# Norm products and all key sums on GpSimd, and a new order of VectorE's work, in a one-layer language model tower

**Trace summary.** The page is one execution under the profiler, slowest core; times in us unless marked ns, Lnnn a source line. Parts: engine busy times, 40 slices in busy tenths (PEclk is TensorE's granted clock), DMA queues, the critical chain, the costliest instruction groups (busy, mean ns, idle before and its releaser), DMA issues. The chain is left out here.

```text
span 973.7 us, 16725 instructions
## 1 busy us (share of the span) xinstructions
PE 848.2 (87%) x6064; PEld 495.6 (51%) x6064; DVE 595.2 (61%) x838; ACT 488.1 (50%) x749; POOL 672.2 (69%) x399
## 2 busy tenths in 40 slices
PE   0689999999997899899998999999989988427996
PEld 0245445555564455455644455556445543427996
DVE  1565667766657777665577777655677751134664
ACT  1345665554545665444457654444456524015664
POOL 3638768887777578689955777887666758233675
PEclk9889999999999899999999999999999999757999
DMA  4200101100010111001000000011000000263331
GB/s 164 70 1 2 34 23 44 29 13 12 13 28 16 26 31 29 9 15 46 24 2 12 23 12 2 23 45 24 5 19 12 12 13 23 74 263 85 92 90 34
DMA packets 48634, 36.44 MB, mean 37 GB/s; under 512 B 32043, under 2 KB 39591, under 8 KB 48560
## 3 DMA queue, kind: packets, MB, share of 16 engines
q1 hardware_dynamic: 43728, 22.83, 9.0%
q0 software_dynamic: 4832, 12.63, 4.1%
HBM read 27.00 MB, written 8.10 MB: 36 GB/s over the span
## 5 line engine op out<-in xcount | busy, mean ns | idle before, releaser
L585 POOL TENSOR_TENSOR psum_keys<-psum_keys,probs 128x1024 f32<-128x1024 f32 x192 | 466.3, 2429 | 197.3 <-ACT probs L610 182.2
L693 DVE TENSOR_REDUCE mx<-max_scores 128x2 f32<-128x1024 f32 x252 | 308.0, 1222 | 205.4 <-PE max_scores L851 202.9
L610 ACT ACTIVATE probs<-scores 128x1024 f32<-128x1024 f32 x256 | 249.5, 1025 | 225.4 <-PE scores L834 223.3
L864 PE MATMUL values<-probs,v 128*64 128x512 f32 x1024 | 251.3, 613 | 0.0
L851 PE MATMUL max_scores<-k_hi,q_for_max 64*128 64x512 f32 x504 | 118.8, 465 | 44.5 <-DVE mx L693 35.1
L864 PEld LDWEIGHTS values<-probs,v 128*64 128x64 f32 x1024 | 71.8, 141 | 120.1 <-issue 112.6
L851 PEld LDWEIGHTS max_scores<-k_hi,q_for_max 64*128 64x128 f32 x504 | 49.4, 188 | 157.4 <-issue 95.7
L834 PE MATMUL scores<-max_rows,ones_rows 64*128 64x512 f32 x512 | 103.5, 395 | 0.0
L832 PE MATMUL scores<-q_hi,k_lo 64*128 64x512 f32 x512 | 102.8, 393 | 0.0
L830 PE MATMUL scores<-q_lo,k_hi 64*128 64x512 f32 x512 | 102.8, 393 | 0.0
L828 PE MATMUL scores<-q_hi,k_hi 64*128 64x512 f32 x512 | 102.6, 393 | 0.0
(11 more groups left out here) (162 smaller groups left out, 946.3 us busy)
## 6 DMA issues: line engine op xcount, KB each, us to landing
den<-den_inverse_rows SPq DMA_DIRECT2D x64, 128.0 KB, 3.0
xs<-sorted_rows SPq DMA_DIRECT2D x39, 129.0 KB, 2.0
expert_weights<-experts SPq DMA_DIRECT2D x8, 578.0 KB, 7.4
sorted_rows<-pad_row_s SPq DMA_DIRECT2D x9, 129.0 KB
max_rows<-neg_max SPq DMA_DIRECT2D x64, 2.0 KB, 2.0
den_by_query<-den SPq DMA_DIRECT2D x64, 2.0 KB
den_inverse_rows<-den_by_query SPq DMA_DIRECT2D x64, 2.0 KB
out<-row_out,row_id POOLq DMA_INDIRECT x39
```

Of the source, the lines that this page charges most:

```text
L585: nc.gpsimd.tensor_tensor(ps[half][:], ps[half][:], pr[:, g % RING, :], ALU.add).then_inc(key_sums, 1)
L610: nc.scalar.activation(pr[:, g % RING, :], s_ps[g % 2][:], ACT.Exp, scale=SCALE).then_inc(exp_done, 1)
L693: nc.vector.tensor_reduce(mx2[:, t, :, kt], max_tile(STEPS * u + 2 * t + kt), AX.X, ALU.max).then_inc(red_done, 1)
L864: last = nc.tensor.matmul(o_ps[r, :], vb[p][:, kt, r], pr[:, g % RING, cols(a)], start=(kt == 0), stop=(kt == TPB - 1))
```

**Timings so far.**

- time, median of 3 runs: 979.55 us (972.38 to 982.26)
- the profiled execution: 975.4 us, its span 973.7 us
- busy, TensorE / its loads: 848.2 (87%) / 495.6 (51%) us
- busy, VectorE / ScalarE / GpSimd: 595.2 (61%) / 488.1 (50%) / 672.2 (69%) us
- mean granted TensorE clock: 0.951 of full speed
- attention stage, first to last exponential: 56.4 to 817.8 us

**Reference program.**

```
h = conv_w rows of token t-1, t, t+1, summed
n = layernorm(h);  q, k, v, t = split(n @ W_qkv)
out1 = softmax(q k^T / 8) v          out2 = D t,  D[i,j] ~ exp(-|i-j|/e), rows normed
h = h + concat(out1, out2) @ W_out + b_out
n = layernorm(h);  e = argmax(n @ Ws + bs);  p = max softmax
h = h + p * (gelu(n @ W1[e] + b1[e]) @ W2[e] + b2[e])
```

**Patch.**

1. GpSimd also makes the first sum of a half: it adds the first two buffers into `psum_keys` after the second exponential (in the timetable at g + 1.5), behind a wait for the `den` product that read that tile last. VectorE's sum and its semaphore are gone; an exponential waits on GpSimd's count alone.
2. Both norms of sequences 1 to 3 (the first norm) and 0 to 2 (the second): VectorE keeps the aggregates and a reciprocal; ScalarE takes the square root straight from the variance with a bias tile; the products that scale and correct the root go to GpSimd, as seven small instructions, each waiting for the one before.
3. `q_for_max` is gone. The products for the maxima take their weights from `q_hi` with a step of two elements, and SyncE writes the maxima by four transfers for each half, in place of two.
4. VectorE's order: the scans are cut in quarters and begin earlier; statistics, aggregates, remainders (`q_lo`, `k_lo`), the choice of the expert and the placing have new times. On ScalarE the square roots of two norms stand side by side and the normalizing copies move; the four scatter pairs of a sequence follow each other at 1.5 steps in place of 4.

```diff
-            if kt > 1:
+            if kt > 0:
                 pool.append((g + 1.5, ("sum", u, half, kt)))
-            elif kt == 1:
-                dve.append((g + 0.35, ("sum", u, half)))
...
-            if kind == "q":
-                act.append((s0 + x + 1.3, ("qm", u, half)))
-            dve.append((s0 + x + 1.5, (kind, u, half)))
+            dve.append((s0 + x + (1.5 if x == -14 else 2.15), (kind, u, half)))
...
-            dve.append((before + 5.3 + 8 * half, ("stats", b, half)))
-        dve.append((before + 19.6, ("var", b)))
-        act.append((before + 19.9, ("sqrt", b)))
-        dve.append((before + 23.3, ("scale", b)))
+            dve.append((before + 3.4 + 8 * half, ("stats", b, half)))
+        dve.append((before + 21.4, ("var", b)))
+        act.append((before + 23.8, ("sqrt", b)))
+        dve.append((before + 25.6, ("root", b)))
+        (pool if b > 0 else dve).append((before + 26.6, ("scale", b)))
...
-        for x, kind, half in ((31.3, "fwd", 0), (39.3, "fwd", 1), (43.3, "both", 1), (47.3, "both", 0)):
-            dve.append((here + x, (kind, b, half)))
+        for x, kind, part in ((27.4, "fwd", 0), (29.4, "fwd", 1), (31.4, "fwd", 2), (35.4, "fwd", 3),
+                              (37.4, "both", 3), (39.4, "both", 2), (43.4, "both", 1), (45.4, "both", 0)):
+            dve.append((here + x, (kind, b, part)))
...
-            dve.append((after + 11.3, ("rstats", b, 0)))
-            dve.append((after + 21.6, ("rstats", b, 1)))
-            dve.append((after + 27.3, ("rvar", b)))
-            act.append((after + 27.8, ("rsqrt", b)))
-            dve.append((after + 29.8, ("rscale", b)))
+            dve.append((after + 13.4, ("rstats", b, 0)))
+            dve.append((after + 19.4, ("rstats", b, 1)))
+            dve.append((after + 23.4, ("rvar", b)))
+            act.append((after + 23.81, ("rsqrt", b)))
+            dve.append((after + 25.61, ("rroot", b)))
+            pool.append((after + 26.61, ("rscale", b)))
...
-            dve.append((after + 51.7, ("choose", b)))
+            dve.append((after + 51.4, ("choose", b)))
...
-                pool.append((after + 60.7 + 4 * i, ("scatter", b, i)))
+                pool.append((after + 64.75 + 1.5 * i, ("scatter", b, i)))
...
+def norm_scale_pool(nc, pool, steps, mv, rs, scale_ready):
...
+    link(nc.gpsimd.tensor_scalar(rs[:, 0, :], mv[:, :, 1], EPS, None, ALU.add))
+    link(nc.gpsimd.tensor_tensor(rs[:, 3, :], rs[:, 2, :], rs[:, 2, :], ALU.mult))
+    link(nc.gpsimd.tensor_tensor(rs[:, 4, :], rs[:, 3, :], rs[:, 0, :], ALU.mult))
+    link(nc.gpsimd.tensor_scalar(rs[:, 5, :], rs[:, 4, :], -0.5, 1.5, ALU.mult, ALU.add))
+    link(nc.gpsimd.tensor_tensor(rs[:, 6, :], rs[:, 5, :], rs[:, 2, :], ALU.mult))
+    link(nc.gpsimd.tensor_scalar(rs[:, 0, :], mv[:, :, 0], -1.0, None, ALU.mult))
+    nc.gpsimd.tensor_tensor(rs[:, 7, :], rs[:, 0, :], rs[:, 6, :], ALU.mult).then_inc(scale_ready, 1)
...
+            return q[:, t // 2 * 2 * P + t % 2:(t // 2 + 1) * 2 * P:2]
...
-                            sp.dma_start(mr[part][r.start:r.start + 1, :].bitcast(F32), nm[:, a, :].bitcast(F32)).then_inc(row_in, 16)
+                            for m in two:
+                                sp.dma_start(mr[part][r.start:r.start + 1, m * 2 * P:(m + 1) * 2 * P].bitcast(F32),
+                                             nm[:, a, 2 * m:2 * m + 2].bitcast(F32)).then_inc(row_in, 16)
...
-                        if kt == 2:
-                            pool.wait_ge(first_sums, n + 1)
+                        if kt > 1:
+                            pool.wait_ge(key_sums, (TPB - 1) * n + kt - 1)
+                            sums = ps[half][:]
                         else:
-                            pool.wait_ge(key_sums, (TPB - 2) * n + kt - 2)
-                        nc.gpsimd.tensor_tensor(ps[half][:], ps[half][:], pr[:, g % RING, :], ALU.add).then_inc(key_sums, 1)
+                            if u > 0:
+                                pool.wait_ge(misc_full, MISC_FULL["den", u - 1, half])
+                            sums = pr[:, (g - 1) % RING, :]
+                        nc.gpsimd.tensor_tensor(ps[half][:], sums, pr[:, g % RING, :], ALU.add).then_inc(key_sums, 1)
...
-                            last = nc.tensor.matmul(max_tile(n)[:, a, :], qm[r, t * P:(t + 1) * P], kh[p][r, cols(kt)], start=True, stop=True)
+                            last = nc.tensor.matmul(max_tile(n)[:, a, :], queries(qh[p], t)[r, :], kh[p][r, cols(kt)], start=True, stop=True)
```

More of the change, by code:

```diff
@@ L233, in norm_stats, with norm_scale @@
     chain.add(len(tiles))
[L236 to L249, removed]
+def norm_scale(nc, dve, chain, mv, rs, scale_ready):
+    nc.vector.tensor_scalar(rs[:, 0, :], mv[:, :, 1], EPS, None, ALU.add).then_inc(chain.sem, 1)
     chain.add(1)
-    dve.wait_ge(chain.sem, chain.n)
     nc.vector.tensor_tensor(rs[:, 3, :], rs[:, 2, :], rs[:, 2, :], ALU.mult).then_inc(chain.sem, 1)
@@ L561, in _ @@
                                                          c.rows[:, t, :], None).then_inc(scattered, 16)
+                    elif kind == "scale":
+                        b = e[1]
+                        pool.wait_ge(root_done, b + 1)
+                        norm_scale_pool(nc, pool, steps, mv[b % 2], rs[b % 2], scale_ready)
+                    elif kind == "rscale":
+                        b = e[1]
+                        pool.wait_ge(rroot_done, b + 1)
+                        norm_scale_pool(nc, pool, steps, mv2, rs2, rscale_ready)
                     elif kind == "xs":
@@ L593, in wait_slot @@
                     act.wait_ge(pv_done, g + 1)
[L594 to L597, removed]
+                    act.wait_ge(key_sums, (TPB - 1) * (2 * u + half) + max(kt, 1))
                 act.wait_ge(m2_full, 1)
@@ L704, in _ @@
                         nc.vector.tensor_tensor(lo[:, cols(part)], place(e), hi[:, cols(part)].bitcast(F32), ALU.subtract).then_inc(lo_done, 1)
-                    elif kind == "sum":
-                        g = STEPS * u + TPB * part + 1
-                        dve.wait_ge(exp_done, g + 1)
-                        if u > 0:
-                            dve.wait_ge(misc_full, MISC_FULL["den", u - 1, part])
-                        nc.vector.tensor_tensor(ps[part][:], pr[:, (g - 1) % RING, :], pr[:, g % RING, :], ALU.add).then_inc(first_sums, 1)
                     elif kind == "rcp":
@@ L728, in _ @@
                             dve.wait_ge(xn_ready, TPB * (u - 1))
-                        norm_var(nc, dve, chain, st, mv[p], rs[p], var_ready)
+                        dve.wait_ge(chain.sem, chain.n)
+                        for t in range(TPB):
+                            nc.vector.bn_aggr(mv[p][:, t, :], st[:, t, :]).then_inc(var_ready, 1)
+                    elif kind == "root":
+                        dve.wait_ge(std_ready, u + 1)
+                        nc.vector.reciprocal(rs[p][:, 2, :], rs[p][:, 1, :]).then_inc(root_done, 1)
                     elif kind == "scale":
-                        norm_scale(nc, dve, chain, mv[p], rs[p], std_ready, u, scale_ready)
+                        dve.wait_ge(root_done, u + 1)
+                        norm_scale(nc, dve, chain, mv[p], rs[p], scale_ready)
                     elif kind == "fwd":
@@ L734, in _ @@
                         if part:
[L735 to L736 removed]
+                            dve.wait_ge(scanned, SCANNED["fwd", u, part - 1])
+                        q = quarter(part)
+                        nc.vector.tensor_tensor_scan(fwd[:, q], rate[:], xs[:, q], fwd[:, q.start - 1:q.start] if part else 0.0,
                                                      ALU.mult, ALU.add).then_inc(scanned, 1)
                     elif kind == "both":
[L739 to L740 removed]
+                        q = quarter(part)
+                        if part == 3:
+                            dve.wait_ge(scanned, SCANNED["fwd", u, 3])
                             nc.vector.tensor_scalar(start[:], fwd[:, SEQ - 1:SEQ], DECAY / (1 - DECAY ** 2), None, ALU.mult).then_inc(start_set, 1)
@@ L745, in _ @@
                         else:
-                            dve.wait_ge(scanned, SCANNED["both", u, 1])
-                        nc.vector.tensor_tensor_scan(both[:, cols(part)][:, ::-1], rate[:], fwd[:, cols(part)][:, ::-1],
-                                                     start[:] if part else both[:, HALF:HALF + 1], ALU.mult, ALU.add).then_inc(scanned, 1)
+                            dve.wait_ge(scanned, SCANNED["both", u, part + 1])
+                        nc.vector.tensor_tensor_scan(both[:, q][:, ::-1], rate[:], fwd[:, q][:, ::-1],
+                                                     start[:] if part == 3 else both[:, q.stop:q.stop + 1], ALU.mult, ALU.add).then_inc(scanned, 1)
                     elif kind == "rstats":
```

87 lines of the change are left out of this document (48 added, 39 removed).

**After the run.** Run time went down by 3.4%.

| | before | after |
|---|---|---|
| time, median (range), ten runs each | 979.54 us (972.38 to 985.65) | 945.02 us (940.56 to 949.73) |
| ratio to before, 95% interval | | 0.9655 (0.962 to 0.9691) |
| the profiled execution, its span | 975.4, 973.7 us | 941.82, 940.1 us |
| attention stage, first to last exponential | 761.4 us | 730.0 us |

The stage gave 31.4 of the 33.6 us between the two profiled executions. First the window over it, columns as in the earlier trace rows, then its waits, columns as in the earlier trace rows.

What follows compares the result with a forecast made beforehand. TensorE's own work, 709 us of the 761.4 us attention stage, sets the pace, the other 52 being stalls. TensorE's gain of 42 less 10 gives 32; 975.4 - 32 = 943, plus 2 is 945 us, range 922 to 966.

Steps and rivals of the forecast that it cites:

- The ten us lost by queues of equal length: Attention stage: TensorE and GpSimd, both 719 us and tied by a five-step ring, cannot both run full; 10 us lost.
- The 4 us of the choice and the statistics ahead of `k_lo`: VectorE's queue: both stand ahead of k's second remainder, delaying the next TensorE job 0.6 us, six times; 4 us lost.
- The norm products, 24 us: Six pairs with norm chains on VectorE: their excess over clean pairs goes when the products leave VectorE; 24 us gained.
- The query copy, 10 us: Query copy for the maxima gone: 6.2 us gained in three pairs, 4 us in sixteen others.
- the term of 6.2 us: Three pairs of 8.17 in place of 6.10 us, where the square root's table loads push the query copy back.
- The other term, 16 pairs at 0.25: Elsewhere, without the query copy, the pair of 5.50 us becomes 5.25; 16 x 0.25 = 4 us gained.
- The first sum, 11 us: First sum off VectorE, where it waits behind GpSimd: three pairs gain 5.5 us, five more 5.7.
- The scans, no difference: VectorE's 32 quarter scans of about 1.13 us lose no more than the halves; ends 10 us less and 28 more.
- Rival (c): Each scan quarter waits a whole GpSimd sum, delaying the reduction and TensorE over 2 us; 1007 us, chance 0.06.
- Small products, strided weights, transfers: GpSimd's small products at 0.2 us each; step-of-two weight loads for the maxima and SyncE's extra row copies cost nothing.
- One of the prediction's signs of being wrong: On VectorE in the changed kernel's trace: scan quarters lasting over 2 us would show the forecast wrong.

Runs made afterwards that it cites:

- `gpsimd_less`: Changed kernel with GpSimd's first sum of a half cut to 8 of 1024 columns from the second head pair on; 936.7 us, 0.9574 of the kernel before.
- `behind_k`: Changed kernel with the choice of the expert in four parts, and statistics and one scan quarter moved behind `k_lo`; 923.27 us, 0.9442 of the kernel before.
- `old_order`: Changed kernel's moves of work with the timetable of before, two scan quarters side by side at each old half's place; 973.74 us, 0.9967 of the kernel before.
- `query_copy`: Changed kernel with `q_for_max`, its copy on ScalarE and two row transfers for four brought back; 944.12 us, 0.9659 of the kernel before.
- `scans_as_halves`: Changed kernel with only its quarter scans put side by side, two and two, at the old halves' places; 978.5 us, 1.0031 of the kernel before.

**Why the prediction came out, and which steps did not.**

**The sum.** It said 945 us, 32 off the profiled execution; the median was 945.0 and the profiled execution 33.6 shorter. The stage of about 730 (730.0), GpSimd's 660 (639), its wait for exponentials under 60 (58.9), TensorE's wait for reductions under 30 (22.2) and the disappearance of the norm's 2.3 us products from VectorE came as written or near it.

Where the stage gained and lost is seen when its step pairs are set side by side in both traces, each from the start of its first exponential to that of the next pair's:

| pairs | gain by the prediction, us | time before less time after, us |
|---|---|---|
| the six with norm products | 24 | 25.0 |
| three of 8.17 (query copy) | 6.2 | 5.9 |
| three of 7.9 (first sum) | 5.5 | 5.5 |
| five more with the first sum | 5.7 | 8.6 |
| the choice, each with the pair after it | | -7.4 |
| all others | | -6.0 |

So the gains came at the pairs where the prediction put them. The losses, 13, are near the 14 that it took off (10 and 4), but the cause that it gave for the 10 cost nothing and the one that it gave for the 4 cost far more. That these two errors cancel, and that the median meets 945 to a tenth of a microsecond, is luck.

**The ten us lost by queues of equal length.** This step failed: GpSimd does lag, but the lag costs the changed kernel nothing that the runs show. The timeline and the window around one such place in the changed kernel:

```profile
432.88 1.94 ACT L637 ACTIVATE probs<-scores 128x1024 f32<-128x1024 f32 x2 [0.75 <-PE scores L861]
...
442.49 7.41 POOL L615 TENSOR_TENSOR psum_keys<-psum_keys,probs 128x1024 f32<-128x1024 f32 x3
```

```profile
420.00:446.00 26.00, 24.95 (x194) 13.87 (x194) 14.92 (x20) 10.79 (x14) 22.74 (x17) 1.00 0.20 57
```

The two exponentials end by 434.82, and the sum of the first of them starts at 442.49, that of the second some 2.5 us later: up to 10 us behind, while TensorE is busy 24.95 of 26.00 us. The ring carries it: exponentials wait 4.4 us in the whole stage, and the stage of `gpsimd_less` is half a microsecond shorter with 64 us less on GpSimd. About as much was lost where the prediction had put 4 us.

**The 4 us of the choice and the statistics ahead of `k_lo`.** This term was mis-sized: 0.6 us six times became 13 us, since the denominator's waits for `k_lo` grew from 8.2 to 21.3, up to 7.8 at once. The step counted the durations that choice and statistics have by themselves. But choice and products alike wait for GpSimd, and GpSimd now has sums in a row to put in front. One quarter of a scan stood there too, which the step left out. `behind_k` takes these waits back, and with them the clock's part, 20 us of the stage.

**The norm products, 24 us.** At their pairs 25 us went, and TensorE's waits for reductions with one of these products ahead of them add up to 20.7 us in the kernel before. Given back in the new order, where they meet other sums, they cost 16 (18 of the stage). Sign and mechanism hold.

**The query copy, 10 us.** Given back in the new order: nothing clear by the time, 3 us of the stage (733.2). That run can't show the term of 6.2 us, as the table loads that were to push the copy back stand elsewhere in the new order. One of the three pairs of 8.17 and the pair after it last 13.3 to 13.5 us together in the kernel before, 11.3 to 11.5 in the changed one, 12.3 in `old_order` (table loads at the old time, no copy) and 11.6 to 11.8 in `query_copy` (copy, table loads elsewhere). So some of the 2 us seems to go with the loads alone, little with the copy alone, and the rest with both together, as the prediction said. The old time of the square root was not tried by itself. The other term, 16 pairs at 0.25, holds: the third pairs of the halves are 4.0 us longer in `query_copy`, all in all.

**The first sum, 11 us.** 14 us went at its pairs. Given back, it costs 3 us by the time, not clear, in the changed kernel and 13 in `behind_k`; by the stages 12 and 16. The term holds, as far as the spread lets one say.

**The scans, no difference.** No run has whole halves with the work moved, so the term is not tested as it stands; TensorE's waits behind scans, 6.5 us before and 4.6 after, fit it. The working under it was off. It took half of the 2.26 us of a half, 1.13, as a quarter's own work, and a quarter alone takes 0.68. That half began at 190.04, in the middle of a sum of the kernel before:

```profile
188.85 5.63 POOL L585 TENSOR_TENSOR psum_keys<-psum_keys,probs 128x1024 f32<-128x1024 f32 x2 [0.94 <-ACT probs L610]
```

The first of these two sums ends near 191.2 (188.85 and the 2.37 of the earlier trace rows, an estimate), so 1.2 us of the 2.26 were a wait. One of the prediction's signs of being wrong shows in part: 9 of the 32 quarters of the changed kernel last over 2 us. Rival (c)'s lock is real, and in `scans_as_halves` it eats the whole gain. The rows point to one quarter in a pair, with a reduction after it that has time, as what keeps it away. The Trainium skill (SBUF — State Buffer, "Who interferes with whom") says that a VectorE instruction with two SBUF inputs and GpSimd reading SBUF hold each other off for the whole instruction. The rows agree: 2.77 and 2.58 us for quarters of 0.68 us. The product that the prediction named for this reads one tensor, `rs`, and two constants (line 259), so it is no case of two inputs. A product with two tensor inputs (both from `rs`) shortly ahead of it is one:

```profile
511.23 0.98 DVE L253 TENSOR_TENSOR rs<-rs 128x8 f32<-128x8 f32 x1
```

It ends at 512.21, when the first sum of the earlier trace rows has just ended (near 512.19, an estimate from 509.82 and 2.37). How much of this reaches the time is set by how many such instructions stand in a row.

**Small products, strided weights, transfers.** Costed at 0.2 us, nothing and nothing: medians of 0.20 to 0.24 us on GpSimd, 192 ns in place of 183 (the 183 that the prediction wanted to see did not come), and no time from step, transfers and copy together, which `query_copy` undoes.

**What to carry to other kernels.**

An operation that shares a lock with a neighbour is priced by the neighbour's run of work, not by its own length: here one at a time cost part of a wait, three in a row cost three whole ones, and everything behind in the queue paid. Cutting alone can make it worse: two quarters side by side took 5.35 us, where a whole half had taken 2.26. So cut such work and place the pieces singly, each with slack behind it, before asking whether its engine is too busy. Full queues with a buffer ring between them can lag by several steps and cost nothing, as GpSimd's did here; look at who waits, and try the full engine with less work, before naming it the bound.

**What the hardware showed that was not expected.**

- A scan over 128x256 takes 0.68 us alone and up to 2.88 beside sums; a cast of 128x8 took 2.10 us, as long as a 128x64 difference (2.04), when sums ran in a row. A product with one tensor input waited too, 2.29 us. Reductions kept their 1.22 us throughout.
- VectorE instructions that wait for sums take turns with them when they stand close together: at the choice 2.04, 1.99 and 2.10 us, one for each of three sums.
- Weight loads with a step of 8 bytes take 192 ns, 5% more than 183. The Trainium skill (SBUF — State Buffer, "Door 1: The DMA port swizzle") states full rate within 16 bytes; the row nearly agrees, and the time does not show the difference.
- The granted clock had a mean of 0.71 in the pair in which TensorE's loads stood for 7.77 us, and 1.00 (2.4 GHz) over the stage of `behind_k`, where the longest wait for a reduction is 2.0 us.
